# The order of scores, projections and values on TensorE within a step of causal attention

## The diff under test

Within a step the single matmuls of the projections stand behind the values, and no longer between the scores and the values. Nothing else differs; the lists of the other engines are the same.

```diff
             for it in range(NIT + 2):
                 if it < NIT:
                     scores(s, it)
-                    for u, j in by_step[it]:
-                        unit(u, j)
 
 
                 if it >= 3 and STEPS[(it - 3) % NST][1] == 0:
                     values(s, it - 3)
                 if it >= 2 and STEPS[(it - 2) % NST][1] != 0:
                     values(s, it - 2)
+                if it < NIT:
+                    for u, j in by_step[it]:
+                        unit(u, j)
```

## The computation

```python
def _L0_attn_ref(x_BSE, w_q, w_k, w_v, w_o):      # 16 heads of 64
    q_BSHK = jnp.einsum('BSE,EHK->BSHK', x_BSE, w_q)
    k_BMHK = jnp.einsum('BSE,EHK->BSHK', x_BSE, w_k)
    v_BMHK = jnp.einsum('BSE,EHK->BSHK', x_BSE, w_v)
    logits_BSHM = jnp.einsum('BSHK,BMHK->BSHM', q_BSHK, k_BMHK) / math.sqrt(Kq)
    mask = jnp.where(qpos >= mpos, 0.0, -jnp.inf)[None, :, None, :]
    probs_BSHM = jax.nn.softmax(logits_BSHM + mask, axis=3)
    out_BSHK = jnp.einsum('BSHM,BMHK->BSHK', probs_BSHM, v_BMHK)
    return jnp.einsum('BSHK,EHK->BSE', out_BSHK, w_o)
...
x = x + _L0_attn_ref(_layernorm(x), w_q, w_k, w_v, w_o)
x = x + _L0_ffn_ref(_layernorm(x), rail_maker, rail_up_proj, w_cproj)
```

## Where the time went without the edit

| | before |
|---|---|
| median of 3 runs, us | 3117.36 (3042.34 to 3263.12) |
| profiled execution, us | 3045.58 |
| its span, us | 3044.0 |
| TensorE matmul busy | 2948.9 us (97%) |
| ScalarE busy | 1417.1 us (47%) |
| VectorE busy | 1459.2 us (48%) |
| exp, L676, of both sequences | 712.6 us |
| scores, L463 | 232.4 us, idle before them 6.1 us |
| values, L493 | 336.6 us, idle before them 24.1 us |

### Profiler output for the unedited kernel

One profiled execution on the slowest core, in us unless ns is written; L12 is line 12 of the kernel. 1 busy time (PEld: TensorE's weight loads), 2 busy tenths in 40 slices (PEclk: granted clock), 3 DMA queues, 4 the chain that ended last, 5 costly groups with the idle time before them and its releaser, 6 DMA issues.

```text
span 3044.0 us, 44314 instructions; the slowest of 8 cores (3035.6 to 3044.0 us)
## 1 busy us (share of the span) xinstructions
PE 2948.9 (97%) x16000; PEld 1261.2 (41%) x16000; DVE 1459.2 (48%) x2412; ACT 1417.1 (47%) x1947; POOL 287.1 (9%) x307
## 2 busy tenths in 40 slices
PE   7899999999999999999999999998999999999999
PEld 3433433344444444444443443433444444444444
DVE  5465565673555533333336555557633333333333
ACT  4698898542232322222229899874322222222221
POOL 3233231000000000000022223200000000000000
PEclk9999999999999999999999999999999999999999
DMA  4976656202213200100180110011011001001002
GB/s 127 115 96 85 98 83 125 70 1 97 84 42 125 70 28 29 56 28 28 48 222 12 19 15 12 12 42 56 28 39 45 28 28 56 28 28 56 28 28 111
DMA packets 41556, 177.29 MB, mean 58 GB/s; under 512 B 4418, under 2 KB 4548, under 8 KB 35396
## 3 DMA queue, kind: packets, MB, share of 16 engines
q0 software_dynamic: 8560, 49.55, 12.2%
q1 hardware_dynamic: 32788, 124.90, 12.0%
HBM read 206.16 MB, written 53.48 MB: 85 GB/s over the span
## 4 chain that ended last, share of the span: by engine, by line
PE 91%; DVE 3%; issue 3%; ACT 2%; DMA 1%; POOL 0%; DVEq 0%; SPq 0%; POOLq 0%; ACTq 0%
PE psA L611 38%; PE psF L611 19%; PE psF L402 8%; PE psA L493 8%; PE psS L463 6%; PE psF L408 4%; PE psF L436 3%; PE psS L515 3%; DMA stg<-xt 1%; PE psS L542 1%; PE psF L530 1%; DVE vs L847 0%; PE psF L445 0%; DVE xbuf L878 0%; ACT dt L687 0%
## 5 line engine op out<-in xcount | busy, mean ns | idle before, releaser
L611 PE MATMUL psA<-hT,wff 128*128 128x512 bf16 x5472 | 1252.7, 379 | 0.0
L694 ACT ACTIVATE hT<-psS 128x2048 bf16<-128x2048 f32 x256 | 480.5, 1877 | 1265.2 <-PE psS L515 1265.1
L964 DVE TENSOR_TENSOR xbuf<-xbuf,psA 128x512 f32<-128x512 f32 x684 | 469.6, 687 | 718.4 <-PE psA L611 718.4
L611 PEld LDWEIGHTS psA<-hT,wff 128*128 128x128 bf16 x5472 | 521.5, 98 | 644.0 <-issue 38.1
L676 ACT ACTIVATE pt<-psS,bias 128x512 bf16<-128x512 f32 (+3 forms) x1280 | 712.6, 629 | 132.1 <-PE psS L463 119.9
L611 PE MATMUL psF<-hT,wff 128*128 128x512 bf16 x2720 | 643.4, 379 | 0.0
L964 DVE TENSOR_TENSOR xbuf<-xbuf,psF 128x512 f32<-128x512 f32 x340 | 233.5, 687 | 355.9 <-PE psF L611 355.9
L611 PEld LDWEIGHTS psF<-hT,wff 128*128 128x128 bf16 x2720 | 259.2, 98 | 320.2 <-issue 19.0
L493 PE MATMUL psA<-pt,vs 128*128 128x512 bf16 (+3 forms) x1280 | 336.6, 353 | 24.1 <-DVE pt L889 11.9
L463 PE MATMUL psS<-qs,ks 64*128 64x512 bf16 (+3 forms) x1280 | 232.4, 359 | 6.1 <-ACT pt L676 5.9
L902 DVE RECIPROCAL dt<-dt 128x128 f32<-128x128 f32 x256 | 231.9, 931 | 9.4 <-ACT dt L687 8.9
(11 more groups left out here) (82 smaller groups left out, 1187.3 us busy)
## 6 DMA issues: line engine op xcount, KB each, us to landing
wff<-wcpb SPq DMA_DIRECT2D x32, 2048.0 KB, 8.7
wcpb<-wcp POOLq DMA_DIRECT2D x16, 2048.0 KB, 19.5
xbuf<-xt SPq DMA_DIRECT2D x16, 1024.0 KB, 14.1
stg<-xt SPq DMA_DIRECT2D x64, 256.0 KB, 4.0
y<-xbuf SPq DMA_DIRECT2D x64, 256.0 KB, 2.4
wk<-wqkv POOLq DMA_DIRECT2D x16, 256.0 KB, 4.3
wq<-wqkv POOLq DMA_DIRECT2D x16, 256.0 KB, 5.5
wv<-wqkv POOLq DMA_DIRECT2D x16, 256.0 KB, 4.2
```

Of the source, the lines that this page charges most:

```text
L611: mm = pe.matmul(cbank(u * NCH + ec), wff_of(s, g)[:, 1024 * ec + 128 * f:1024 * ec + 128 * f + 128], hT[u % 2][:, 512 * f:512 * f + 512], ...
L694: act.activation(hT[u % 2][:, 2048 * h:2048 * h + 2048], psS[:], AF.Gelu).then_inc(gelu, 1)
L964: dve.tensor_add(xx, xx, cbank(u * NCH + ec)).then_inc(c_add, 1)
```

## A guess before measuring

The prediction took TensorE as the bound in attention, ScalarE close behind. From 3044 us it added 36 for block ends and 20 for masks, less 8 for psF: 3092 us, 8 times in 10 between 3048 and 3135 us.

## Timing with the edit

Change in run time: +0.89%.

The changed kernel is slightly slower: the ratio of its time to that of the kernel before is 1.0089, 95% interval 1.0078 to 1.0100, about 27 us. The medians of seven runs each are 3071.83 us and 3048.66 us. (The 3117.36 us ahead of the prediction are the median of three runs, two of which had fallen into a slower state that some executions of any kernel here show; such runs are left out of every ratio, but not out of the medians.)

A forecast was written before the change was run, and what follows sets the result against it.

The forecast's parts named there:

- The waits at a block's end: Attention, TensorE before a block's first values: uncovered wait for ScalarE's denominators copy, 56 x 0.65 = 36 us more.
- The copy hardly comes earlier: At a block's end: ScalarE's denominators copy stands behind an exp in its list, so it hardly moves earlier; no separate size.
- The masks: Attention, values without projections as cover wait where VectorE is held by a copy or reciprocal: 256 x 0.08, 20 us more.
- the first term: The 36 us predicted for TensorE's waits at block ends, 0.65 us at each of 56 blocks.
- Banks of psF: Projections' accumulator banks likely to be free a little earlier, perhaps 8 us less.
- Time that TensorE loses isn't won back: In attention TensorE is the bound, so its lost time isn't regained by waiting less elsewhere; no separate size.

## Afterwards

### Why the prediction was right or wrong

The main cause of the outcome, 0.89% more time: at the end of every block of queries ScalarE must copy the softmax's denominators out of the only accumulator, psA, before the next block's first values can start, and with the projections behind the values TensorE has nothing to do in that time. Its waits before values, for the copies and the mask together, rose from 15.6 to 46.4 us on core 3. Only the 64 steps in which a block's first values stand matter. With the old order put back in those alone the kernel took 1.0001 times the time before; with the new order in those alone 1.0084 times; with the full change 1.0089 times. Leaving out one of ScalarE's two copies of a block was worth 1.1% in the new order and 0.2% in the old one.

The waits at a block's end: right in mechanism, and close in size. The prediction took the time from the end of the scores to the start of the values, 0.8 us, less 0.15 us waited before, for 56 blocks, 36 us. Measured, a typical pair's four block starts wait 1.14, 0.55, 0.55 and 0.80 us where they had waited 0.80 us once, which is 2.24 us more; 13 pairs were like this, not 14, and over the whole core the waits at block starts grew by 29.5 us. The one block from which 0.8 us was read waits just those 0.80 us, but it had not waited 0.15 us before (the trace shows no wait there), and it was not typical: two of a pair's four blocks wait 0.55 us, and one had waited 0.80 us already.

"The copy hardly comes earlier": right. From the scores to the first values it took 1.18 us before and 1.19 us after. Putting the copies ahead of the exp by hand made things worse, 1.0208 times the time before, with 68.8 us of waits of scores for exps.

The masks: this is the step that failed. Without the projections as cover, the values were to wait for VectorE's masks wherever VectorE was busy with something else. That was put at +20 us, 0.08 us for each of 256 masks, beside the 4.7 us that 100 masks had cost under cover. But those 4.7 us were six waits, five of 0.80 and one of 0.66 us, each at the start of a pair's first block, where the copies and the mask end 0.18 us apart. They belonged to the first term. Away from block starts the waits for masks rose from 2.8 to 4.1 us, by 1.3 us in place of 20. With the old order put back at the block starts alone, a further wait for a mask of 0.20 to 0.25 us shows in one place of twelve pairs, 2.5 us together. All waits put down to masks are 7.3 us less than before in the kernel after, since the copy is now the last to come at a pair's first block.

Banks of psF (the accumulators of the projections) free earlier, -8 us: the right sign, half the size. The waits that name VectorE's copy of V out of such a bank fell from 5.0 to 1.6 us and from 12.3 to 11.5 us, 4.2 us together.

The sum: 29.5 us of block starts, 1.3 us of masks, -4.2 us for psF, and -2.1 us in the waits of scores for exps give 24.5 us, against 22.5 us on core 3 and 27 us by the ratio. The predicted 3092 us was 48 us above the span it started from, and the measured median of 3071.83 us lies 20 us below it. That this is just the size of the mask term is in part luck: the first term was 6.5 us too high and the psF term 4 us too favourable, and the median of the kernel before lies 5 us above the 3044 us of the start. The direction argued was slower, and slower it is, by 0.89%, which lies within the 2% that were given a chance of 0.60. The 3044 us of the profiled execution were a good start: over seven runs the kernel before has a median of 3048.66 us. Against the median known at the time, 3117.36 us, the same 3092 us reads as faster, and the prediction doesn't say which of the two it means; its terms and its chances argue for slower.

"Time that TensorE loses isn't won back": mostly right. Of the 2.24 us by which a pair's waits before values grew, 0.7 us came back elsewhere in the pair.

### What to carry to other kernels

Work that is independent of a chain is best kept for the place where TensorE would otherwise wait for another engine to empty an accumulator; one step in ten was all of it here, and the order in the other nine was worth nothing that the runs could tell from noise. A small wait in the profile shows how well something is covered, not how cheap it is: waits of 3.7 us for the two copies of the denominators hid that just one of the two costs 1.1% once uncovered. Before a wait is multiplied by a count, list its single occurrences: the 11.9 us put down to masks were 17 waits, twelve of them at the start of a pair, and not 256 thin ones. And where two releasers end close together, only the sum of their waits can be compared between kernels.

### What the runs showed of the hardware

Nothing on the chip itself was unexpected. ScalarE took 0.58 us to copy 64x512 fp32 values out of PSUM, and VectorE 0.68 to 0.69 us. ScalarE did its list strictly in order, which the run with the copies first shows: the exps of a step started only when the copies had ended. The Trainium skill, PSUM — Partial Sum Buffer, Engine vs sequencer instructions, says that "ScalarE/VectorE/GpSimdE queues are strict FIFO"; the trace agrees, with the exps that started at 295.94 us right behind the copy that began at 295.34 us and took 0.58 us.
